# High and low parts of the normed rows turned by DMA instead of by TensorE

### Which function is being tuned?

```python
x = x + 0.5 * ffn(layernorm(x), rhs)          # int8-rounded, per-row and per-column scales
u = layernorm(x)                              # "u", the normed rows
q, k, v, g = u @ Wq, u @ Wk, u @ Wv, u @ Wg
gk = log_sigmoid(u @ Wgk1 @ Wgk2 + bgk2) / 16
h = h * exp(gk) + k (x) v;  o = (q * scale) @ h        # scan over time, 16 heads
o = o * rsqrt(mean(o * o) + eps) * gnw * silu(g)
x = x + o @ Wo
x = x + 0.5 * ffn(layernorm(x), rhs)
```

### What was edited?

In rounds 4 to 10 the parts are made row by row, before any transposition: ScalarE casts u to a bf16 high part in BC (free once K has been scaled), and VectorE subtracts it from u in place. SyncE then turns the four bf16 tiles with transposing DMAs into UTH and UTL, after the last G matmul of the round before. The transposes on TensorE for these rounds are gone, and so are their PSUM waits. The casts and subtractions stand earlier in the programs of ScalarE and VectorE. Rounds 0 to 3 are as before.

```diff
     def pe_v(e, r, il, h):
         if h == 0:
-            e.wait_ge(*at("v_ul", r, il))
+            e.wait_ge(*(at("v_ul", r, il) if r <= NP else (d_uth[il], 16 * (r - NP))))
...
         for x, lo in ((UTH, 0), (UTH, 1), (UTL, 0)):
+            if x is UTL and h == 0 and r > NP:
+                e.wait_ge(d_utl[il], 16 * (r - NP))
...
     def pe_z(e, r):
-        e.wait_ge(*at("v_ul", r, 1))
+        if r > NP:
+            e.wait_ge(d_uth[1], 16 * (r - NP))
+            e.wait_ge(d_utl[1], 16 * (r - NP))
+        else:
+            e.wait_ge(*at("v_ul", r, 1))
...
@@ tensor_body, full rounds
             pe_g(e, r, 3, between=lambda: pe_ms(e, r, 0))
-            if more:
-                for il in range(2):
-                    pe_u(e, r + 1, il)
             pe_o(e, r, 1)
...
     def dve_ul(e, n, il):
         e.wait_ge(*at("a_uh", n, il))
+        if n > NP:
+            e.drain()
+            done(e.tensor_tensor(u_lo(il), (YB, SCR)[il][:, :], u_hi(il), ALU.subtract), "v_ul", n, il)
+            return
...
@@ vector_body, full rounds
             dve_am(e, r, 0)
+            if more:
+                dve_ul(e, r + 1, 0)
             dve_gs(e, r, 0)
             dve_gc(e, r, 1)
             dve_h(e, r, 0)
+            if more:
+                dve_ul(e, r + 1, 1)
...
             dve_gc(e, r, 3)
-            if more:
-                dve_ul(e, r + 1, 0)
             dve_gs(e, r, 3)
             dve_of(e, r, 0)
-            if more:
-                dve_ul(e, r + 1, 1)
...
     def act_uh(e, n, il):
+        if n > NP:
+            e.wait_ge(*at("v_u", n, il))
+            e.wait_ge(*at("v_kt", n - 1, 1))
+            done(e.copy(u_hi(il), (YB, SCR)[il][:, :]), "a_uh", n, il)
+            return
...
+    def u_turn(e, n):
+        turned = lambda x, il: x[:, :].rearrange("p (c x) -> p c x", x=256)[:, :, il * 128:(il + 1) * 128]
+        e.wait_ge(*at("t_g", n - 1, 3))
+        for il in range(2):
+            e.wait_ge(*at("a_uh", n, il))
+            e.dma_start_transpose(turned(UTH, il), u_hi(il)).then_inc(d_uth[il], 16)
+            e.wait_ge(*at("v_ul", n, il))
+            e.dma_start_transpose(turned(UTL, il), u_lo(il)).then_inc(d_utl[il], 16)
...
@@ sync_body
                     x_load(e, n + 1, il)
             if n > NP:
+                u_turn(e, n)
                 o_store(e, n - 1, 0)
```

More of the change, by code:

```diff
@@ L137, in signal @@
         S[name] = Signal(sem(name), keys)
-    for nm in ("t_u", "v_t1", "v_x2", "v_var2", "v_u", "v_ul", "a_istd2", "a_uh"):
+    for nm in ("v_t1", "v_x2", "v_var2", "v_u", "v_ul", "a_istd2", "a_uh"):
         signal(nm, fronts)
-    for nm in ("t_uq", "a_uq"):
+    for nm in ("t_uq", "a_uq", "t_u"):
         signal(nm, [(n, il) for n, il in fronts if n <= NP])
@@ L183, in build_program @@
     d_uq = [sem("d_uq0"), sem("d_uq1")]
+    d_uth, d_utl = [sem("d_uth0"), sem("d_uth1")], [sem("d_utl0"), sem("d_utl1")]
     d_small, d_gwo, d_wo, d_o = sem("d_small"), sem("d_gwo"), sem("d_wo"), sem("d_o")
@@ L304, in pe_u @@
         e.wait_ge(*at("v_u", n, il))
[L305 to L310, removed]
+        if il == 1:
             e.wait_ge(*(at("v_h", n - 1, 1) if n > 0 else at("a_abc")))
@@ L409, in pe_s @@
                 e.wait_ge(*at("v_h", r - 1, 1))
-            if il == 1 and r + 1 < NR:
-                e.wait_ge(*at("v_ul", r + 1, 0))
         for mc in range(4):
@@ L465, in pe_ms @@
             e.wait_ge(*at("v_am", r, 1))
-        elif r + 1 < NR:
-            e.wait_ge(*at("v_ul", r + 1, 1))
+        else:
+            e.wait_ge(*at("a_ms", r, 0, 1))
         for pr in range(2):
@@ L627, in dve_stats @@
             if n > 0:
-                e.wait_ge(*at("t_u", n - 1, il))
+                e.wait_ge(*(at("t_u", n - 1, il) if n - 1 <= NP else (d_utl[il], 16 * (n - 1 - NP))))
             e.tensor_scalar(dst[:, :], row(il), MV[:, 2 * il:2 * il + 1], None, ALU.subtract)
@@ L673, in dve_u, with u_hi, u_lo @@
                              ALU.subtract, op1=ALU.mult), "v_u", n, il)
+    def u_hi(il):
+        return BC[:, il * 512:(il + 1) * 512].bitcast(BF16)
+    def u_lo(il):
+        return (YB, SCR)[il][:, 0:512].bitcast(BF16)
     def dve_ul(e, n, il):
         e.wait_ge(*at("a_uh", n, il))
+        if n > NP:
+            e.drain()
+            done(e.tensor_tensor(u_lo(il), (YB, SCR)[il][:, :], u_hi(il), ALU.subtract), "v_ul", n, il)
+            return
         cols = lambda u: u[:, :].rearrange("p (c x) -> p c x", x=256)[:, :, il * 128:(il + 1) * 128]
@@ L1053, in scalar_body @@
                 act_istd2(e, r + 1, 1)
+                for il in range(2):
+                    act_uh(e, r + 1, il)
             act_g(e, r, 0)
@@ L1065, in scalar_body @@
             act_g(e, r, 3)
-            if more:
-                act_uh(e, r + 1, 0)
             act_sg(e, r, 3)
-            if more:
-                act_uh(e, r + 1, 1)
             act_ofh(e, r, 0)
```

### What does the profiler show before the change?

One profiled execution on the slowest core, in us unless ns is written; L12 is line 12 of the kernel. 1 busy time (PEld: TensorE's weight loads), 2 busy tenths in 40 slices (PEclk: granted clock), 3 DMA queues, 4 the chain that ended last, 5 costly groups with the idle time before them and its releaser, 6 DMA issues.

```text
span 1174.8 us, 21593 instructions; the slowest of 8 cores (1166.1 to 1174.8 us)
## 1 busy us (share of the span) xinstructions
PE 1099.4 (94%) x8468; PEld 715.3 (61%) x8468; DVE 680.8 (58%) x1095; ACT 323.8 (28%) x558; POOL 153.5 (13%) x158
## 2 busy tenths in 40 slices
PE   4569798999999999999999999999999999999996
PEld 3236354647857857857857857857858734444442
DVE  6685858464374374374374375375342456666665
ACT  2513131330451451451451451451451410000000
POOL 1388876200000000000000000000000000000000
PEclk9689898999999999999999999999999999999998
DMA  8434433122012012012012022011006213444342
GB/s 283 123 81 118 142 126 108 55 64 64 19 46 64 20 46 63 20 46 64 20 45 64 20 46 64 19 46 46 2 37 198 91 63 96 130 146 139 126 108 89
DMA packets 58595, 92.42 MB, mean 79 GB/s; under 512 B 36608, under 2 KB 36608, under 8 KB 58496
## 3 DMA queue, kind: packets, MB, share of 16 engines
q1 hardware_dynamic: 37088, 71.12, 18.9%
q0 software_dynamic: 4224, 14.68, 4.0%
q10 hardware_dynamic: 17184, 5.25, 2.4%
HBM read 53.81 MB, written 29.36 MB: 71 GB/s over the span
## 4 chain that ended last, share of the span: by engine, by line
PE 88%; DVE 5%; DVEq 2%; ACT 2%; issue 1%; DMA 1%; ACTq 0%
PE PS L328 19%; PE PS L367 16%; PE PS L488 14%; PE PS L383 14%; PE PS L299 6%; PE PS L497 5%; PE PS L450 2%; PE PS L470 2%; PE PS L351 2%; PE PS L314 2%; PE PS L431 1%; PE PS L458 1%; DMA XS<-x 1%; DVE BC L692 1%; DVE XS L664 1%
## 5 line engine op out<-in xcount | busy, mean ns | idle before, releaser
L488 PE MATMUL PS<-WV,WQ 128*128 128x512 bf16 x768 | 169.9, 382 | 2.8 <-ACT R L964 2.8
L328 PE MATMUL PS<-WV,UTH 128*128 128x512 bf16 x704 | 162.9, 385 | 1.4 <-DVE UTL L679 1.1
L488 PEld LDWEIGHTS PS<-WV,WQ 128*128 128x128 bf16 x768 | 75.4, 98 | 95.1 <-issue 5.9
L383 PE MATMUL PS<-UTH,WG 128*128 128x256 bf16 x1024 | 128.9, 273 | 0.0
L328 PEld LDWEIGHTS PS<-WV,UTH 128*128 128x128 bf16 x704 | 68.1, 99 | 87.2 <-issue 13.2
L383 PEld LDWEIGHTS PS<-UTH,WG 128*128 128x128 bf16 x1024 | 98.8, 98 | 17.6 <-issue 4.6
L1145 POOL TENSOR_SCALAR HBD<-HS,PAR 128x256 f32<-128x256 f32 x32 | 17.9, 572 | 692.7 <-PE PS L458 549.1
L367 PE MATMUL PS<-UTH,WK 128*128 128x256 bf16 x704 | 87.5, 273 | 0.0
L328 PE MATMUL PS<-WV,UTL 128*128 128x512 bf16 x352 | 83.2, 379 | 0.0
L299 PE MATMUL PS<-WF,UQT 128*128 128x512 bf16 x320 | 74.0, 385 | 3.4 <-ACT UQT L895 3.4
L367 PEld LDWEIGHTS PS<-UTH,WK 128*128 128x128 bf16 x704 | 68.8, 98 | 11.5
(11 more groups left out here) (167 smaller groups left out, 1641.0 us busy)
## 6 DMA issues: line engine op xcount, KB each, us to landing
XS<-x SPq DMA_DIRECT2D x20, 512.0 KB, 4.0
x2s<-XS SPq DMA_DIRECT2D x16, 512.0 KB, 2.6
os<-OFS SPq DMA_DIRECT2D x16, 512.0 KB, 2.8
WQ<-os SPq DMA_DIRECT2D x16, 512.0 KB, 5.1
WK<-x2s SPq DMA_DIRECT2D x16, 512.0 KB, 3.5
y<-WK SPq DMA_DIRECT2D x16, 512.0 KB, 2.6
WG<-wf SPq DMA_DIRECT2D x8, 512.0 KB, 12.6
WQ<-wv SPq DMA_DIRECT2D x4, 512.0 KB, 18.9
```

What stands on the lines that cost most here:

```text
L328: ins = e.matmul(ps, x[:, dt * 256 + il * 128:dt * 256 + (il + 1) * 128], WV[:, c:c + 512], start=(n == 0), stop=(n == 23))
L383: ins = e.matmul(ps[:, m * 256:(m + 1) * 256], WG[:, c:c + 128], x[:, dt * 256:(dt + 1) * 256], start=(n == 0), stop=(n == 23))
L488: ins = e.matmul(ps, OT[t % 4][:, b:b + 128], WV[:, c:c + 512], start=(n == 0), stop=(n == 23))
```

### How long did it take before?

| what | value |
|---|---|
| time, median of 3 | 1177.93 us (1176.37 to 1178.46) |
| the profiled execution's own time | 1176.73 us |
| its span, slowest core | 1174.8 us |
| TensorE busy | 1099.4 us, 94% |
| VectorE busy | 680.8 us, 58% |
| ScalarE busy | 323.8 us, 28% |
| TensorE's share of the chain that ended last | 88% |
| fp32 transposes of u (L314) in that chain | 2% |
| q10, the queue of transposing DMAs | 17184 packets, 2.4% of 16 engines |

### Faster or slower?

About level: a run takes 0.44% less time than it did.

| | before | after |
|---|---|---|
| time, median of 6 runs each | 1176.83 us (1174.36 to 1178.46) | 1171.43 us (1169.46 to 1173.96) |
| profiled execution: its time, its span on the slowest core | 1176.73, 1174.8 us | 1173.96, 1172.0 us |
| TensorE busy | 1099.4 us | 1092.2 us |
| first V matmul of round 3 to that of round 10, mean of 8 cores | 616.0 us | 609.7 us |

The ratio is 0.9956, with a 95% interval of 0.9937 to 0.9975: the change saves 5.4 us, by the interval 2.9 to 7.4. Executions in which the cores of one die ran at a lower clock than the others are left out of all comparisons, those of the experiments too.

What follows compares the result with a forecast made beforehand. TensorE, busy 94% of the span, was taken to bound the kernel. 1177.9 - 12.9 (transposes removed) + 3.5 (waits added) = 1168.5 us, with 8 chances in 10 for 1164.5 to 1177.5 us.

Steps and rivals of the forecast that it cites:

- Removal, 7 x 1.84 = 12.9 us: TensorE, seven rounds after the first full one: sixteen fp32 transposes gone, 1.84 us a round up to the score-times-value matmuls, 12.9 us saved.
- Landing in 3.1 us: First transposing DMA after the last G matmul: lands 3.1 us after issue, against 3.57 us of TensorE work left before V.
- The range of 0.0 to 1.2 us a round: TensorE's wait before the first V matmul, for a landing about 3.3 to 4.5 us after G ends; likeliest 0.5 us.
- The wait, 7 x 0.5 = 3.5 us: Added before the first V matmul in seven rounds: TensorE waits for the first DMA's result, 0.5 us each, 3.5 us.
- the worst landing, 4.4 us: Longest time from issue to landing cited for a transposing DMA of the same size, where 3.1 us is usual.
- The way to the other side: Four queued transposes share DMA engines, first lands 6 us after G; about 1182 us; slower by over 0.2%: chance 0.11.
- The casts and subtractions in the G stage: ScalarE's copies and VectorE's subtractions, 1.23 us each, move where VectorE idles 2.95 us; they should not reach TensorE.

### Why was the prediction right in direction and high in size?

The forecast was 1168.5 us from 1177.9, a saving of 9.4 us. The measured saving is 5.4 us (1176.83 to 1171.43).

The main cause of the gain: sixteen fp32 transposes a round left TensorE, which is the engine that sets the end. With the transfers and their wait taken away altogether (TensorE then uses old parts of u), the time was 1166.87 us, and the stretch from the first V matmul of round 3 to that of round 10 went from 616.0 to 605.6 us, by 10.4 us. In the changed kernel it went to 609.7 us: about 4 us of the 10.4 are given back while TensorE waits for the high part of u.

The 4.0 us by which the saving was overstated are thus 2.5 us too much removed, 0.6 us too little added (4.1 us given back against 3.5), and 0.9 us that lie outside this stretch.

Removal, 7 x 1.84 = 12.9 us: right in kind, 2.5 us too high. Ahead of each new round's second V unit TensorE must have ScalarE's squares of the last outputs, which hang on VectorE and ScalarE and moved up by 0.55 us only. That took back 0.17 to 0.66 us in six rounds, 2.1 us in all, and 0.6 us is the ordinary step from G to the outputs. The step that failed is that the whole distance between two rows of TensorE's timeline was counted as gain, without asking what the next waits were already close to.

Landing in 3.1 us, counted from the start of the issue, and 3.57 us of work to cover it: right. In undisturbed rounds the transfer landed after 3.2 us and V was delayed by 0.09 us, less than the 0.5 us taken as likeliest. The range of 0.0 to 1.2 us a round rested on the question whether the 3.1 us count from the start of the issue or from its end; its upper end does not follow from the numbers given (4.5 - 3.57 is 0.9).

The wait, 7 x 0.5 = 3.5 us: this term was mis-sized, and that it is near the 4.1 us given back is luck. The wait is 0.09 us in three of the seven rounds and 1.2 to 1.65 us in rounds 4, 5 and 8, with round 9 between them, 5.4 us in sum. (1.5 us of it stands in place of the wait for the squares, which is 2.1 us without the transfers and 0.5 us with them; that leaves 3.9 us, and two cores that begin the stretch at half clock add 0.3.) The cause is TensorE's own instruction stream, which comes in packets of 16 KB, one for about 255 recorded instructions. Two things show it:

- In the changed kernel and four like it that move u by plain copies (the stretch is 610.2 us with these instead of 609.7), V was late in 97 of 97 cases in which such a packet started 1.0 to 2.6 us after the issue of the transfer, by 1.62 us on average; where it started earlier than 0.3 us or later than 3.2 us, in 0 of 135.
- With 64 small matmuls added to the start-up of the kernel with copies, which moves the packets by half their distance and leaves the full rounds as they are, the waits went from rounds 4, 5, 8 and 9 to rounds 6, 7 and 10.

The trace before already held it: of the transposing DMAs of the same size, the two slowest in each core, 3.75 to 4.72 us to landing where 3.1 us is the rule, had such a packet 0.93 to 1.80 us behind their issue. The forecast named the worst landing, 4.4 us, but it went into no term: nobody asked when it comes.

The Trainium skill states in Advanced Engine Details and Errata, section ISA Cache, that a line of that cache is 16 KB, 256 instructions. The trace agrees: 67 packets of 16 KB in 1172 us, about 255 recorded TensorE instructions apart.

The way to the other side, four transfers sharing the DMA engines so that the first lands some 6 us after G: it did not happen. With all four queued the first landed after 3.2 us in undisturbed rounds. With plain copies and each second transfer held back until the first had landed, the same rounds waited, 4.4 us in all against 5.4.

The casts and subtractions in the G stage: right, they cost nothing seen. The kernel that kept them and moved nothing had no new idle time on TensorE in the G stage.

What stays open: why the part from the first V matmul of round 10 to the end of the last matmul took 0.9 us more on average (311.8 to 312.6 us). Four cores of eight after, one before, have 3.4 us at half clock between 925 and 980 us and take 313.3 to 313.9 us there, where the others take 311.3 to 312.0. One profile of each kernel doesn't tell whether the change has a hand in it, but in the six kernels derived from the changed one 28 cores of 48 have such a piece, against one of eight before, and the one that moves nothing to UTH and UTL has it in four. So it points to the change, and not to its transfers; the mechanism is not shown.

### What carries over to other kernels?

When work moves from the busiest engine to a DMA, compare the landing time with the work that covers it, and take the slowest landing seen as an event with a cause. Here 3.6 us of cover was enough for a transfer of 3.2 us and not for one with an instruction packet in it (4.8 us); some 1.6 us more cover, or an issue that much earlier, would be the thing to look for. No run tried it.

A gap closed on one engine is worth its full length only if whatever the engine waits for next was ready that much earlier.

### What did the runs show of the hardware?

A single 16 KB packet of an engine's instruction stream, itself 0.9 to 1.9 us long, made a transfer between SBUF tiles land after 3.9 to 5.5 us, 4.8 us on average, instead of 3.2 us, when it started 1.0 to 2.6 us behind the issue. With a plain copy under way alone, one of its 16 completion marks came late and fifteen on time, and no 256-byte piece took over 0.06 us. With transposing DMAs some twenty of the 256-byte packets took up to 1.6 us instead of 0.02 us, and for about a microsecond hardly any other began. For the time this made no difference (stretch 609.7 us turned, 610.2 us copied). The same 16 KB as sixteen packets of 1 KB, sent by GpSimd in the same place, left most rounds alone.

A transposing DMA of [128, 1024] bf16 between SBUF tiles took 1.24 to 1.28 us of the issuing queue and, undisturbed, landed after 3.2 us; a plain copy in pieces of 256 bytes took 0.65 us of the queue and landed after 3.0 to 3.1 us, 2.9 us when no other was queued behind it.
